# An extra 256-column product after the hop of 142 rows of a DTW recurrence, its result unused

### Which function is being tuned?

```python
def _pairwise_euclidean(a, b):
    aa = jnp.sum(a * a, axis=-1)[:, None]
    bb = jnp.sum(b * b, axis=-1)[None, :]
    ab = a @ b.T
    return jnp.sqrt(jnp.maximum(aa + bb - 2.0 * ab, 0.0))

def _dtw_cost(D):
    row0 = jnp.cumsum(D[0])
    def row_step(prev_row, d_row):
        first = d_row[0] + prev_row[0]
        def col_step(left, inp):
            d_ij, up, diag = inp
            r = d_ij + jnp.minimum(jnp.minimum(up, left), diag)
            return (r, r)
        _, rest = lax.scan(col_step, first, (d_row[1:], prev_row[1:], prev_row[:-1]))
        row = jnp.concatenate([first[None], rest])
        return (row, row)
    _, rows = lax.scan(row_step, row0, D[1:])
    return jnp.concatenate([row0[None], rows], axis=0)
...
x = x + _L0_xattn_ref(_layernorm(x), ctx_1024, ...)   # cross attention over 12544 keys
x = x + _L0_attn_ref(_layernorm(x), ...)
x = x + _L0_ffn_ref(_layernorm(x), ...)               # routed experts
x = x + _L1_xattn_ref(ctx_1024, _layernorm(x))        # the DTW alignment
x = x + _L1_attn_ref(_layernorm(x), ...)
x = x + _L1_ffn_ref(_layernorm(x), ...)
```

### What does the change do?

In each recurrence row from 48 to 189, 142 rows, TensorE multiplies the identity matrix by the 128x256 f32 tile xm2T into PSUM bank 6 right behind the hop. Nothing waits for this product, it waits for nothing but TensorE's order, and nothing reads it.

```diff
             for s in range(TS - 1):
                 pe.wait_ge(S["scan_done"], s + 1)
                 at = s % (TR * TU) * TW + TB
                 nc.tensor.matmul(bank[0:TL, 4 + s % 2, 0:1], shift[0:TL, 0:TL], cost_ring[0:TL, at:at + 1], start=True, stop=True).then_inc(S["row_inputs"], 1)
                 n, part = CPRE + s // 4, s % 4
                 if n < CN:
 ...
                     if part == 3:
                         last.then_inc(S["dist_sum"], 1)
+                else:
+                    nc.tensor.matmul(bank[:, 6, 0:D], ident[:, :], xm2T.rearrange("p c q -> p (c q)"), start=True, stop=True)
```

### What did one profiled run look like?

How to read it: one execution, slowest core, us unless ns; L and a number is a source line. 1 busy time by engine, 2 the same in 40 slices (tenths; PEclk the granted TensorE clock), 3 DMA queues, 4 the chain that set the end, 5 groups by cost and what they waited for, 6 DMA issues and landing times.

```text
span 913.5 us, 13302 instructions
## 1 busy us (share of the span) xinstructions
PE 623.0 (68%) x5097; PEld 381.6 (42%) x5097; DVE 459.8 (50%) x742; ACT 322.7 (35%) x626; POOL 152.0 (17%) x276
## 2 busy tenths in 40 slices
PE   6999999879989788795978983333335970000785
PEld 3444444357767557463335552222223530000473
DVE  4777777550000161624015778999998893000325
ACT  3555666458878623211541110000000871000242
POOL 3455554420000000004000000000002601223000
PEclk9999999979999975998995555555555995555758
DMA  7656676410070080900997427333681740000200
GB/s 255 213 200 229 219 240 211 138 57 4 4 268 4 10 328 0 343 6 0 263 321 214 133 83 177 93 94 93 162 225 36 213 142 6 0 0 0 60 1 6
DMA packets 71832, 115.30 MB, mean 126 GB/s; under 512 B 7676, under 2 KB 45022, under 8 KB 71705
## 3 DMA queue, kind: packets, MB, share of 16 engines
q1 hardware_dynamic: 49050, 88.66, 31.6%
q10 hardware_dynamic: 22624, 25.54, 8.8%
q0 software_dynamic: 96, 0.26, 0.1%
HBM read 85.30 MB, written 29.14 MB: 125 GB/s over the span
## 4 chain that ended last, share of the span: by engine, by line
PE 48%; DVE 26%; ACT 8%; POOLq 6%; issue 5%; DMA 4%; POOL 2%; SPq 0%; ACTq 0%; DVEq 0%
DVE arena L983 9%; PE bank L1306 7%; PE bank L1292 7%; DVE maxes L809 7%; PE bank L1144 6%; PE bank L1106 6%; ACT arena L643 5%; PE bank L1095 5%; POOLq L573 4%; DVE arena L1014 3%; PE bank L1256 3%; DMA query_blocks<-norms_d 2%; POOL arena L575 2%; PE bank L1272 2%; POOLq L575 2%
## 5 line engine op out<-in xcount | busy, mean ns | idle before, releaser
L983 DVE TENSOR_TENSOR_SCAN arena<-arena,bank 64x197 f32<-64x197 f32 x191 | 119.3, 624 | 74.5 <-PE bank L1306 44.3
L1306 PE MATMUL bank<-arena,shift 64*64 64x1 f32 x380 | 69.8, 251 | 103.8 <-DVE arena L983 103.6
L809 DVE TENSOR_REDUCE maxes<-bank 128x4 f32<-128x1792 f32 (+3 forms) x53 | 106.5, 2009 | 53.8 <-PE bank L1106 53.8
L1306 PEld LDWEIGHTS bank<-arena,shift 64*64 64x64 f32 x380 | 53.6, 199 | 130.7 <-DVE arena L983 126.2
L643 ACT ACTIVATE arena<-bank 128x1024 f32<-128x1024 f32 (+1 forms) x94 | 89.7, 1008 | 29.3 <-PE bank L1144 29.3
L1095 PE MATMUL bank<-arena,w_kv 128*128 128x448 f32 (+3 forms) x212 | 89.8, 547 | 2.4 <-POOL arena L547 2.4
L1292 PE MATMUL bank<-arena,w_kv 128*128 128x196 f32 (+1 forms) x176 | 80.6, 570 | 13.1 <-DMA query_blocks<-norms_d 8.9
L537 POOL TENSOR_TENSOR norm_rows<-norm_rows 128x256 f32<-128x256 f32 x97 | 70.5, 727 | 92.5 <-ACT query_blocks L618 86.5
L722 ACT ACTIVATE arena<-bank,choice_consts 128x784 f32<-128x784 f32 x16 | 14.0, 908 | 166.0 <-PE bank L1329 164.0
L987 DVE TENSOR_TENSOR arena<-arena 64x196 f32<-64x196 f32 x190 | 67.6, 356 | 6.5
L604 ACT ACTIVATE arena<-bank,b_keys,keep 128x448 f32<-128x448 f32 (+3 forms) x53 | 38.2, 721 | 81.4 <-PE bank L1095 81.4
(11 more groups left out here) (200 smaller groups left out, 889.7 us busy)
## 6 DMA issues: line engine op xcount, KB each, us to landing
norm_rows<-in_ctx SPq DMA_DIRECT2D x49, 256.0 KB, 3.0
prefix_d<-norm_rows SPq DMA_DIRECT2D x49, 256.0 KB, 2.1
arena<-in_ctxT SPq DMA_DIRECT2D x32, 392.0 KB
arena<-in_ctxT ACTq DMA_DIRECT2D x12, 896.0 KB, 6.0
cost_d<-arena SPq DMA_DIRECT2D x27, 344.8 KB, 3.5
arena<-cost_d ACTq DMA_DIRECT2D x10, 788.0 KB, 5.8
dist_d<-arena ACTq DMA_DIRECT2D x32, 197.0 KB, 4.8
arena<-dist_d SPq DMA_DIRECT2D x18, 344.8 KB
```

What stands on the lines that cost most here:

```text
L809: nc.vector.tensor_reduce(maxes[:, :, SLOT[n]:SLOT[n] + 1], bank[:, 4:8, 0:num], AX.X, ALU.max).then_inc(S["tops_taken"], 1)
L983: nc.vector.tensor_tensor_scan(cost_ring[0:TL, at:at + TW], pair[0:TL, :], dist_ring[n][0:TL, s % TU * TW:(s % TU + 1) * TW], bank[0:TL, 4 ...
L1306: nc.tensor.matmul(bank[0:TL, 4 + s % 2, 0:1], shift[0:TL, 0:TL], cost_ring[0:TL, at:at + 1], start=True, stop=True).then_inc(S["row_input ...
```

### How long did it take before?

| what | value |
|---|---|
| time, median of 3 runs | 915.81 us (911.39 to 927.1) |
| profiled execution, its own time | 915.23 us |
| span of its trace | 913.5 us |
| mean granted TensorE clock over the span | 0.772 |
| L983, the scan | 191 times, mean 624 ns, 119.3 us |
| L987, the minimum | 190 times, mean 356 ns, 67.6 us |
| L1306, the hop | 380 passes, mean 251 ns; idle before it 103.8 us, of which the scan ends 103.6 us |

### Faster or slower?

The kernel now needs 5.8% more time.

| | kernel before | changed kernel |
|---|---|---|
| median, us | 913.65 (4 runs) | 969.74 (4 runs, 969.1 to 970.5) |
| ratio to before | | 1.058, 95% interval 1.053 to 1.063 |
| span of the profiled execution, us | 913.5 | 967.8 |
| mean granted TensorE clock | 0.772 | 0.748 |

A forecast was written before the change was run, and what follows sets the result against it. The loop of scan and hop bounds the changed rows, at half clock, with the product delaying the next hop. 915.8 us + 51 us for longer rows - 2 us of hidden load wait = 965; forecast 964 us, range 906 to 972.

The forecast's parts named there:

- The row: Rows 48 to 189: with the product a row takes about 1.45 us instead of 1.09 us, 51 us more.
- The load wait: In the 142 changed rows, about 2 us of waiting for a distance load is hidden by the slower pace.
- The clock: In the changed rows TensorE's clock stays at half, as in the rows with pieces from 485 to 540 us.
- its rival: Changed rows: denser stream lifts clock to full, product fits, rows take 1.05 us; about 907 us (within 2%: 0.25).
- the case that the clock is at full during the rows: Walk back: starting at full clock wins some 3 us more, beside 6 us in the rows.
- its base of 915.8 us: Whole kernel: the time before the change, to which 51 us was added and from which 2 us was taken.

### Why was the prediction right, and where its sum fell short?

The prediction was that TensorE stays at half clock, that the 256-column product then doesn't fit into the gap before the next hop, and that 142 rows go from 1.09 to 1.45 us each, for 964 us in all. The kernel took 969.7 us, 5.8% more than before. The main cause is shown: at half clock the unused product ends after the scan that the next hop (the 64x1 product that hands a row's last values on) waits for. The hop, behind the product in TensorE's order, starts late, and a row takes 1.45 us instead of 1.09 us.

- **The row.** Forecast 1.45 us, from a row of 1.25 us with a 196-column product plus 60 columns in two passes; measured 1.45 us. (The time of a column came out at 1.67 ns, where 0.65 us / 392 is 1.66 ns, and the terms add up to 964.8 us; neither matters.) The rows from 48 on took 206.0 us instead of 156.4 us, +49.6 us against 49 us forecast. This one term is nearly all of the loss.
- **The load wait.** About 2 us of a wait for distances were to be hidden by the slower rows. In the kernel before, the row that starts at 551.11 us took 3.15 us instead of 1.09 us; in the changed kernel no row from 48 on took more than 1.46 us.
- **Length, not presence.** With 128 columns instead of 256 the product fits: the rows went back to 1.09 us, that stretch to 156.0 us, and the whole to 1.006 of the time before (1.002 to 1.010). So a product behind the hop doesn't lengthen a row in itself; only what sticks out over the gap does.
- **The clock.** The prediction argued that the clock would stay at half because the older rows, with a 196-column product, had kept it there for 55 us. It stayed at 0.50 through all 142 rows in both traces of the changed kernel. But the argument didn't reach far: with two products a row the clock went to full at the end of the third row. The kernel before also shows both levels for one loop. Its rows with the 196-column product ran at full clock (the hop 0.27 us) until TensorE waited 3.64 us for a load at 479 us, and at half clock (the hop 0.37 us) from then on:

```profile
478.74 0.27 PE L1306 MATMUL bank<-arena,shift 64*64 64x1 f32 x2
482.65 1.02 PE L1292 MATMUL bank<-arena,w_kv 128*128 128x196 f32 x2 [3.64 <-DMA query_blocks<-norms_d]
483.60 0.37 PE L1306 MATMUL bank<-arena,shift 64*64 64x1 f32 x2
```

The mechanism that the prediction gave to its rival, a product that fits at full clock, is real: with a train of eight products behind the hop of row 48 and one product in each row after it, the clock rose during the train and stayed at 1.00 for about 150 us, a row took 1.05 us, and the kernel ran at 0.998 of the time before (0.994 to 1.002). The same product costs about 50 us or nothing, depending on the clock.
- **What the sum left out.** The forecast gave 49 us over its base of 915.8 us; the medians differ by 56.1 us and the two spans by 54.3 us. The step that failed is a silent one, that all behind the rows stays as it was. The first part of the walk back became 1.9 us shorter (the clock rose about 1.2 us into it instead of about 5 us); the prediction had counted such a gain only for the case that the clock is at full during the rows. The stretch from the path trace (its first copy on GpSimd) to the end became 7.7 us longer, above all because the last expert products ran at half clock (2.20 us an expert instead of 1.21 us). A second trace of the changed kernel shows the same, with 5.0 us; the trace of the kernel before and four of variants with other products don't. Why isn't settled.

The Trainium skill, "Trainium Kernel Development and Optimization", section Performance Expectations, calls matmul busy time a bad metric for how close a kernel is to its limit, since matmuls are pipelined. This trace agrees in so far as TensorE counts as busy for all of the time in the changed rows, though at half its clock (a stretch in us; its length, then busy time and instructions of TensorE, its weight loads, VectorE, ScalarE and GpSimd; the granted clock, the DMA share and GB/s):

```profile
560.00:600.00 40.00, 40.00 (x112) 21.86 (x111) 27.02 (x55) 0.00 (x0) 0.00 (x0) 0.50 0.29 71
```

The Trainium skill, "TensorE: Matmul & The Clock Gate", section What's actually happening, says that the throttled clock is the default and activity releases it. The run with the train agrees (0.50 before it, 1.00 from 549 us on). In the row above, the clock stayed at 0.50 through 40 us that all count as busy.

### What carries over to other kernels?

Before filling an engine's gap, compare the filler with the gap at the clock that holds there: here a gap of 0.72 us took 128 columns without a longer row, and 256 columns cost 0.36 us a row because the next hop stands behind them. Filler meant to hold a clock must first have a clock to hold: in this kernel a train of eight products without gaps raised it, one product a row then held it, and one product a row alone, from half clock, never raised it. Even so there was next to nothing to win: at full clock a row took 1.05 us instead of 1.09 us, because VectorE's minimum, which the next scan waits for too, had ended only hundredths of a microsecond ahead of the hop.

### What did the runs show of the hardware?

- In these runs raising the clock took more work than holding it. One 256-column product a row held the clock at 1.00 for about 150 us after a train of eight, and left it at 0.50 for 206 us without one. Two a row raised it from 0.50 at the end of the third row, after some 7 us.
- Hops alone lost the clock some 5 us after the train (six rows of 0.99 to 1.05 us), with idle times of no more than 0.78 us between them.
- With twice the unused work the kernel was faster: 1.027 of the time before with two products a row (1.018 to 1.037), against 1.058 with one (1.053 to 1.063).
